# Values of two pairs of blocks at once in every second slot, three probability buffers, and SyncE's list with the token block at its head

### What does this kernel compute?

```python
def attention(query, key, value, ...):
    q, k, v = (proj(W, bias, x).reshape(b, HD, H, n) for ...)
    q, k = rotary(q), rotary(k)
    scores = jnp.einsum('bdhn,bdhm->bhnm', q, k) / np.float32(np.sqrt(HD))
    prob = jax.nn.softmax(scores, axis=-1)
    x = jnp.einsum('bhnm,bdhm->bdhn', prob, v)
    return jnp.einsum('oi,bin->bon', Wm, x.reshape(b, d_model, n)) + bm[None, :, None]

def ffn(x, ...):
    scores = jax.nn.sigmoid(jnp.einsum('ed,btd->bte', gate_w, x)) + gate_b
    weights, indices = jax.lax.top_k(scores, 4)
    weights = weights / weights.sum(-1, keepdims=True)
    shared_out = jax.nn.silu(x @ w1_shared) * (x @ w3_shared) @ w2_shared
    ...                     # per expert: silu((x @ w1) * (x @ w3)) @ w2
    return shared_out + routed_out

x = x + attention(layernorm(x), ctx, ctx)
x = x + ffn(layernorm(x))
```

### What was edited?

The values of a group of heads g, both halves c, are computed together in slots 2, 4 and 6 of the step and for the last group in slot 0 of the next step, with one semaphore count for each group. The probabilities get three buffers in place of two. The values' operand `vt` is packed at 9 columns for each head in place of 32; a matmul still reads 32 columns, those of the next heads among them, of which nothing is read later. The copies of the attention's output (`take_xo`) move to slot 5 and to slot 1 of the next step. SyncE's list in a step becomes: token block, maxima, split loads, split stores, context block, w13 slice. The block of ones comes from `rows` in place of `vt`; one conversion of the expert indices is dropped, and a small tensor lies elsewhere.

```diff
--- before.py
+++ after.py
@@ -49,6 +49,9 @@
 
 QSLOTS = 4
 CSLOTS = 5
+PSLOTS = 3
+VR = HD + 1
+VW = H * VR + 32 - VR + 1
 
 
 C_ID, C_U, C_IOTA, C_EOFF, C_J128 = 0, 128, 256, 272, 288
@@ -122,8 +124,8 @@
         qs = sb("qs", [P, QSLOTS, HG, N], F32R)
 
         values_at = here()
-        pt = sb("pt", [P, 2, HJ, N])
-        vt = sb("vt", [P, 2, NC, H, 32])
+        pt = sb("pt", [P, PSLOTS, HJ, N])
+        vt = sb("vt", [P, 2, NC, VW])
         ab = sb("ab", [P, 2, 2, N])
         hl = sb("hl", [P, 2, 2, N], F32R)
         rot = sb("rot", [P, 2, N])
@@ -165,10 +167,10 @@
         w13_hi, w2_lo, xtt = over(
             keys_at, values_at, ("w13_hi", [P, 2, E, 2 * HID], F32R), ("w2_lo", [P, 2, E, N], F32R),
             ("xtt", [P, 2, 2, 2 * P], F32R))
-        w2_hi, tril, padrow = over(
-            values_at, route_at, ("w2_hi", [P, 2, E, N], F32R), ("tril", [P, E, E], F32), ("padrow", [P, ROW], F32))
-        big, tab, h1, hu, hs, hst, ysb, xt, meta = over(
-            route_at, end_at, ("big", [P, E, E], F32), ("tab", [P, 10, E], F32),
+        w2_hi, padrow = over(
+            values_at, route_at, ("w2_hi", [P, 2, E, N], F32R), ("padrow", [P, ROW], F32))
+        tril, big, tab, h1, hu, hs, hst, ysb, xt, meta = over(
+            route_at, end_at, ("tril", [P, E, E], F32), ("big", [P, E, E], F32), ("tab", [P, 10, E], F32),
             ("h1", [P, 2, HID], F32), ("hu", [P, 2, HID], F32), ("hs", [P, 2, 2 * P], F32),
             ("hst", [P, 2, 3, P], F32R),
             ("ysb", [P, TS, N], F32), ("xt", [P, TS, N], F32), ("meta", [P, LT, ROW - N], F32))
@@ -309,8 +311,10 @@
 
         @block.sync
         def _(sp):
-            def load(b):
+            def load_x(b):
                 sp.dma_start(x_all[:, b, :], x[b]).then_inc(x_loaded[b % CSLOTS], 16)
+
+            def load_ctx(b):
                 if b >= CSLOTS:
                     sp.wait_ge(vt_ready, b - CSLOTS + 1)
                     sp.wait_ge(projk_ready, b - CSLOTS + 1)
@@ -350,34 +354,38 @@
                 sp.dma_start(qs[QK:QKM, q].rearrange("r g n -> r (g n)").bitcast(F32),
                              mstage[s].rearrange("j t a n -> (j t) (a n)")).then_inc(m_loaded[q], 16)
 
-            load(0)
+            load_x(0)
+            load_ctx(0)
             for dst, src in SMALL:
                 sp.dma_start(dst[:], src).then_inc(w_loaded, 16)
-            load(1)
-            load(2)
-
-            sp.wait_ge(fill_done, 3)
+            for b in (1, 2):
+                load_x(b)
+                load_ctx(b)
+
+            sp.wait_ge(fill_done, 4)
             sp.wait_ge(zero_done, 2)
-            ones = vt[0:2].rearrange("p s c h r -> p (s c h r)").rearrange("p (a n) -> p a n", n=N)
+            ones = rows[0:2].rearrange("p s k r -> p (s k r)")[:, 0:2 * HG * N].rearrange("p (a n) -> p a n", n=N)
             for q in range(0, QSLOTS, 2):
                 for j in range(HJ):
                     r = QK + 2 * j
                     sp.dma_start(kbd[r:r + 2, q:q + 2, :, j, :].rearrange("p q g n -> p (q g) n").bitcast(F32), ones)\
                         .then_inc(keyones, 16)
             for t in STEPS:
+                if t + 4 >= 3 and live(t + 4):
+                    load_x(t + 4)
+                if live(t - 1):
+                    load_max(t - 1)
                 if live(t + 1):
                     load_split(t + 1)
-                if live(t - 1):
-                    load_max(t - 1)
-                if t + 4 >= 3 and live(t + 4):
-                    load(t + 4)
                 if live(t + 2):
                     stage_split(t + 2)
+                if t + 4 >= 3 and live(t + 4):
+                    load_ctx(t + 4)
                 if live(t):
                     sp.dma_start(w13_lo[:, :, t, :].bitcast(F32), w13[:, :, t, :]).then_inc(w13_loaded, 16)
 
             sp.wait_ge(t_ready, 16 * B)
-            sp.wait_ge(pv_done, PAIRS * B)
+            sp.wait_ge(pv_done, HG * B)
             sp.dma_start(w2_lo[:].rearrange("p c e n -> p (c e n)").bitcast(F32), w2.rearrange("p c e n -> p (c e n)")).then_inc(w2_loaded, 16)
             pad(sp, PAD_SP, pad_stored)
             for i in range(2):
@@ -420,6 +428,7 @@
         def _(pool):
             for q in (0, 1):
                 pool.memset(kbd[:, q].rearrange("p g j n -> p (g j n)").bitcast(F32), 0.0).then_inc(fill_done, 1)
+            pool.memset(rows[:], 1.0).then_inc(fill_done, 1)
             pool.memset(vt[:], 1.0).then_inc(fill_done, 1)
 
             def normal(b, step, done):
@@ -506,13 +515,13 @@
                     v = 16 * b + 2 * p + hh
                     act.wait_ge(t_ready, v + 1)
                     pair = PAIRS * b + p
-                    if pair >= 2:
-                        act.wait_ge(pv_done, pair - 1)
-                    act.activation(pt[:, pair % 2, 2 * hh:2 * hh + 2, :].rearrange("p j n -> p (j n)"), t_ps[hh][:, :],
+                    if pair >= PSLOTS:
+                        act.wait_ge(pv_done, (pair - PSLOTS) // NC + 1)
+                    act.activation(pt[:, pair % PSLOTS, 2 * hh:2 * hh + 2, :].rearrange("p j n -> p (j n)"), t_ps[hh][:, :],
                                    ACT.Exp, scale=SCALE).then_inc(exp_done, 1)
 
             def take_xo(b, half):
-                act.wait_ge(pv_done, PAIRS * b + 4 * (half + 1))
+                act.wait_ge(pv_done, HG * b + 2 * (half + 1))
                 if b >= 1:
                     act.wait_ge(xot_ready, 2 * (b - 1) + half + 1)
                 act.activation(xo[:, 2 * half:2 * half + 2, :].rearrange("p g n -> p (g n)"), o_ps[half][:, :],
@@ -563,6 +572,8 @@
                     if p == 0 and live(t + 2):
                         take_ab(t + 2, 1)
                         take_ab(t + 2, 0)
+                    if p == 1 and live(t - 3):
+                        take_xo(t - 3, 1)
                     if p == 1 and live(t - 1):
                         nm_high(t - 1)
                     if p == 2 and live(t - 4):
@@ -573,7 +584,7 @@
                         gate(t - 4)
                     if p == 4 and live(t + 2):
                         high(t + 2)
-                    if p == 4 and live(t - 2):
+                    if p == 5 and live(t - 2):
                         take_xo(t - 2, 0)
                     if p == 6 and live(t - 4):
                         take_sht(t - 4)
@@ -583,8 +594,6 @@
                     if t == B + 3 and p in (2, 3, 6, 7):
                         for e in range(*{2: (0, 3), 3: (3, 6), 6: (6, 11), 7: (11, E)}[p]):
                             split_w2(e)
-                if live(t - 2):
-                    take_xo(t - 2, 1)
 
             pad(act, PAD_ACT, pad_stored)
 
@@ -685,16 +694,17 @@
                                        qs[0:QKM, b % QSLOTS, g, :], start=True, stop=True)
                     mm.then_inc(t_ready, 1)
 
-            def values(b, p):
-                g, c = p // NC, p % NC
-                pe.wait_ge(exp_done, 16 * b + 2 * p + 2)
-                if p % 4 == 0 and b >= 1:
-                    pe.wait_ge(xo_taken, 2 * (b - 1) + p // 4 + 1)
-                if p == 0:
+            def values(b, g):
+                pe.wait_ge(exp_done, 16 * b + 4 * g + 4)
+                if g % 2 == 0 and b >= 1:
+                    pe.wait_ge(xo_taken, 2 * (b - 1) + g // 2 + 1)
+                if g == 0:
                     pe.wait_ge(vt_taken, b + 1)
-                for j in range(HJ):
-                    mm = pe.matmul(bank(o_ps, g)[32 * j:32 * j + 32, :], vt[:, b % 2, c, g * HJ + j, :],
-                                   pt[:, (PAIRS * b + p) % 2, j, :], start=(c == 0), stop=(c == NC - 1))
+                for c in range(NC):
+                    for j in range(HJ):
+                        at = (g * HJ + j) * VR
+                        mm = pe.matmul(bank(o_ps, g)[32 * j:32 * j + 32, :], vt[:, b % 2, c, at:at + 32],
+                                       pt[:, (PAIRS * b + NC * g + c) % PSLOTS, j, :], start=(c == 0), stop=(c == NC - 1))
                 mm.then_inc(pv_done, 1)
 
             def turn_max(b):
@@ -802,8 +812,10 @@
                         pe.wait_ge(m_loaded[(t - 2) % QSLOTS], 16 * ((t - 2) // QSLOTS + 1))
                     if live(t - 2):
                         scores_t(t - 2, p)
-                        if p > 0:
-                            values(t - 2, p - 1)
+                        if p in (2, 4, 6):
+                            values(t - 2, p // 2 - 1)
+                    if p == 0 and live(t - 3):
+                        values(t - 3, HG - 1)
                     if p == 0 and live(t + 2):
                         project_q(t + 2)
                     if p == 1 and live(t - 1):
@@ -830,8 +842,6 @@
                         shared(t - 4)
                     if p == 7 and live(t + 3):
                         project_k(t + 3)
-                if live(t - 2):
-                    values(t - 2, PAIRS - 1)
             pe.wait_ge(plan_step, 19)
```

(19 more changed lines are left out.)

### What did one profiled run look like?

One profiled execution on the slowest core, in us unless ns is written; L12 is line 12 of the kernel. 1 busy time (PEld: TensorE's weight loads), 2 busy tenths in 40 slices (PEclk: granted clock), 3 DMA queues, 4 the chain that ended last, 5 costly groups with the idle time before them and its releaser, 6 DMA issues.

```text
span 665.7 us, 14162 instructions
## 1 busy us (share of the span) xinstructions
PE 542.6 (82%) x3618; PEld 392.7 (59%) x3618; DVE 475.4 (71%) x1326; ACT 343.3 (52%) x898; POOL 274.4 (41%) x299
## 2 busy tenths in 40 slices
PE   3158899999999999999998996408999999999600
PEld 2024556666566665666565663207899998998500
DVE  5056567787687787777885545896888788888577
ACT  1111366566467664666564676715666666666300
POOL 6533222465446553464423333431444444444400
PEclk9666699999799998999998998558999999999855
DMA  4135444354445544453443105263544444442097
GB/s 142 48 116 138 113 107 124 112 145 129 117 131 133 127 127 122 107 138 111 122 133 101 37 33 236 80 165 90 135 123 121 129 116 114 118 123 82 9 365 261
DMA packets 70261, 82.81 MB, mean 124 GB/s; under 512 B 19411, under 2 KB 61786, under 8 KB 70067
## 3 DMA queue, kind: packets, MB, share of 16 engines
q1 hardware_dynamic: 60067, 61.85, 33.1%
q0 software_dynamic: 7104, 17.39, 8.8%
q10 hardware_dynamic: 3024, 2.76, 1.3%
HBM read 47.67 MB, written 36.26 MB: 126 GB/s over the span
## 4 chain that ended last, share of the span: by engine, by line
PE 34%; DMA 33%; SPq 23%; DVE 4%; issue 4%; ACT 1%; POOL 1%; DVEq 0%; POOLq 0%; ACTq 0%
DMA stage<-hl 24%; PE t_ps L861 11%; SPq L327 8%; SPq L339 8%; PE m_ps L883 7%; DMA mstage<-nmt 4%; PE s_ps L850 4%; PE o_ps L873 3%; PE o_ps L696 2%; PE t_ps L684 2%; DMA out<-yo 2%; PE m_ps L752 1%; SPq L348 1%; DVE yh L1229 1%; SPq L313 1%
## 5 line engine op out<-in xcount | busy, mean ns | idle before, releaser
L934 DVE TENSOR_REDUCE nm<-s_ps 128x2 f32<-128x512 f32 x256 | 171.0, 681 | 74.5 <-PE s_ps L673 72.8
L511 ACT ACTIVATE pt<-t_ps 128x512 f32<-128x512 f32 x256 | 139.3, 599 | 66.7 <-PE t_ps L684 65.3
L673 PE MATMUL s_ps<-kbd,qs 96*128 96x512 f32 x256 | 109.2, 504 | 21.9 <-DMA kbd<-stage 16.1
L479 POOL DMA_INDIRECT ys<-ysb,meta x80 | 78.8, 985 | 111.2 <-DVE ysb L1206 109.0
L684 PE MATMUL t_ps<-qs,kbd 104*128 104x256 f32 x512 | 91.6, 298 | 12.1 <-ACT pt L511 7.0
L684 PEld LDWEIGHTS t_ps<-qs,kbd 104*128 104x128 f32 x512 | 78.6, 193 | 30.4 <-ACT pt L511 13.6
L696 PE MATMUL o_ps<-pt,vt 128*32 128x256 f32 x1024 | 83.9, 400 | 0.0
L861 PE MATMUL t_ps<-w_hi,xtt 128*128 x320 | 79.2, 329 | 0.0
L673 PEld LDWEIGHTS s_ps<-kbd,qs 96*128 96x128 f32 x256 | 47.6, 205 | 46.7 <-DMA kbd<-stage 18.1
L458 POOL DMA_INDIRECT xs<-rows,slotu x64 | 65.0, 1016 | 21.6 <-issue 17.5
L430 POOL TENSOR_SCALAR rstd<-mv 128x1 f32<-128x1 f32 x32 | 8.0, 250 | 149.7 <-DVE mv L977 94.4
(11 more groups left out here) (133 smaller groups left out, 1002.1 us busy)
## 6 DMA issues: line engine op xcount, KB each, us to landing
stage<-hl SPq DMA_DIRECT2D x96, 128.0 KB
xt<-xs SPq DMA_DIRECT2D x80, 128.0 KB
yg<-ys SPq DMA_DIRECT2D x16, 512.0 KB, 5.4
qs<-stage SPq DMA_DIRECT2D x16, 384.0 KB
kbd<-stage SPq DMA_DIRECT2D x64, 96.0 KB
w_lo<-w SPq DMA_DIRECT2D x16, 352.0 KB, 8.9
w_lo<-w SPq DMA_DIRECT2D x1, 4096.0 KB, 13.2
x_all<-x SPq DMA_DIRECT2D x16, 128.0 KB, 2.2
```

The costliest lines, as they stand in the source:

```text
L479: pool.indirect_dma_start(ys, bass.IndirectOffsetOnAxis(ap=meta[:, i % LT, 1:2].bitcast(U32), axis=0), ysb[:, i % TS, :], None, bounds_che ...
L511: act.activation(pt[:, pair % 2, 2 * hh:2 * hh + 2, :].rearrange("p j n -> p (j n)"), t_ps[hh][:, :], ACT.Exp, scale=SCALE).then_inc(exp_d ...
L673: mm = pe.matmul(s_ps[hh][:, :], qs[0:QK, b % QSLOTS, g, c * P:(c + 1) * P], kbd[0:QK, b % QSLOTS, g, 2 * hh:2 * hh + 2, :].rearrange("p j ...
L934: dve.tensor_reduce(nm[:, b % 2, at:at + HG * NC + 1:HG * NC], s_ps[hh][:, :].rearrange("p (j n) -> p j n", j=2), AX.X, ALU.max, negate=Tr ...
```

### What were the times without the change?

| What | Value |
| --- | --- |
| Time, median of 3 runs | 661.67 us (656.74 to 662.45) |
| Profiled execution, its own time | 667.7 us |
| Profiled execution, span | 665.7 us |
| TensorE (PE) busy, share of the span | 542.6 us, 82% |
| VectorE (DVE) busy | 475.4 us, 71% |
| ScalarE (ACT) busy | 343.3 us, 52% |
| GpSimd (POOL) busy | 274.4 us, 41% |
| SyncE's queue (q1), share of the DMA engines | 61.85 MB, 33.1% |
| Mean granted TensorE clock, share of full speed | 0.888 |

### What happened to the run time?

New time over old: 0.9705, so faster.

The kernel with the change takes 641.22 us (median of 4 runs, 640.26 to 641.68), the kernel before 660.87 us (4 runs, 656.74 to 662.45): a ratio of 0.9705, 95% interval 0.9674 to 0.9735, or 19.7 us less. The profiled execution took 640.26 us with a span of 638.4 us. The profiled execution of before (667.7 us) was slower than any timed run of that time, so the two traces differ by 27.3 us in span, more than the kernels do.

A forecast was written before the change was run, and what follows sets the result against it. SyncE's list was taken to bound the attention, then TensorE at about 20.2 us a step; 1.5 us saved in each of 15 steps, 23 us, other effects about cancelling, gave 639 us, range 620 to 657.

The forecast's parts named there:

- the list of SyncE paced the attention: Middle of the kernel, sixteen blocks through attention: SyncE's list sets the pace, no engine waited for within a turn of 21.7 us.
- one turn of 21.7 us: SyncE's list before: 10.6 us to the stores' landing, 3.3 split loads, 3.9 maxima and block loads, 3.9 issuing next stores.
- 1.5 us of the 3.9 us saved come back: SyncE's turn: maxima's trip and block loads (3.9 us) leave it; maxima queued behind staging and w13 slice return about 1.5 us.
- The turn of 19.3 us: SyncE's list after the change: 21.7 us, less 3.9 us removed, plus 1.5 us returned.
- TensorE takes over as the limit at about 20.2 us a step: Attention steps: with the list's turn at 19.3 us, TensorE, busy 48.54 us in 50, limits the step to about 20.2 us.
- the saving is 1.5 us in each of 15 steps, 23 us: Attention: each of 15 steps falls to about 20.2 us, saving 1.5 us, 23 us in all.
- the 1.4 us a step for which ScalarE waited: Before its high part ScalarE stood 16.7 us in 260 for the stores, delaying exponentials and TensorE; 1.4 us a step regained.
- joining the values brings little: TensorE's values in attention: they keep every column and lose only some changes between narrow and full tiles, so little gain.
- the third buffer pays for the later slot: Attention: the third probability buffer makes up for the values' later slot; no size given.

### Why was the prediction right?

The prediction was 639 us, in a range of 620 to 657; the kernel takes 641.22 us. What sped it up is SyncE's list. The new list alone brought the kernel before (662.32 us in the runs beside it) to 646.19 us; the rest of the change with the old list measured 664.29, no gain. With the new list in place the rest of the change, the joined values and the third buffer above all, brings the last 5 us.

- **That the list of SyncE paced the attention** was right. Before, SyncE waited only for its own transfers (83.4 us from 100 us to 340 us); nine of its turns averaged 22.1 us (132.93 to 331.59 us), where one turn of 21.7 us had been read. The two moves in the list were worth roughly equally much: with the joined values, the median went from 664.29 to 653.36 us when the context block went behind the stores and the token block to the head, and to 641.22 when the maxima went ahead of the split loads too. The four runs of the kernel between the two lie from 645.98 to 655.76 us, so the halves are rough.
- **That 1.5 us of the 3.9 us saved come back**, as the maxima queue behind the stores, was right in kind and rough in size. The wait for the landing of the maxima's stores grew from 1.3 to 3.0 us a turn. What counts in the turn is the way from the issue of the last staging store to that of the first split load. With the new list alone it is 11.1 us in three early turns in which SyncE waits at most 1.0 us for the maxima to be computed, against 8.4 us before: 2.7 us come back there. The turn of 19.3 us that followed was not seen in the middle steps, where TensorE holds the list back; those three early turns average 18.0 us, where before they took 19.7.
- **That TensorE takes over as the limit at about 20.2 us a step** was right: 20.43 us, with 67% of the whole chain on TensorE, where it was 34%. In the middle steps it is not quite alone: from 100 us to 340 us VectorE's maxima hold 9% of the chain.
- **That the saving is 1.5 us in each of 15 steps, 23 us** gave nearly the right sum (19.7 us), in part from other places. The 15 turns of the list began long before the first merge matmul, which runs once for each block, and that is not earlier at all (103.81 beside 103.65 us). The ten steps behind it lose 15.3 us, 1.5 us each as forecast, and the five last ones 10.9 us, 2.2 us each. These figures are from two traces that lie 27.3 us apart, more than the 19.7 us of the medians.
- **That TensorE's gain is the 1.4 us a step for which ScalarE waited** named the right wait, but not what it sets off. Three times in the trace of before, a wait of TensorE (1.16, 1.41 and 1.64 us) was followed by a fall of its clock to 1.2 GHz. With the new list, alone or with the rest, the traces have none from 100 to 380 us. The Trainium skill, in "TensorE: Matmul & The Clock Gate", section "HAM oscillation", says that waits for DMA between stretches of matmuls drop the clock and make the next stretch start slow, in its example waits of about 3 to 5 us; the trace agrees in that each fall stands at a wait, but the wait at the fall at 172 us is of 1.16 us only. The wait reached TensorE because ScalarE's high part, held until the stores landed (2.43 us, to 168.85 us), had the exponentials behind it. The Trainium skill says in "PSUM — Partial Sum Buffer", section "Engine vs sequencer instructions": "ScalarE/VectorE/GpSimdE queues are strict FIFO"; the trace agrees, as the exponentials start at 169.87 us, after the high part.
- **What the falls of the clock cost in the whole** is not shown. The two middle steps with a fall took 24.95 and 25.21 us, together 7.9 us more than two steps at the average of the other eight, 21.1 us. But the list sets the pace, and TensorE catches up with it: the steps right behind the first fall took 20.6 and 21.0 us, and the turns of the list around it 22.1 and 22.4 us, as elsewhere. Only behind the second fall is one turn longer, 24.4 us. So the list's pace of 22.1 us a turn explains the middle steps (21.9 us on average) with little left for the clock. How many falls the timed runs of before have is not known either.
- **That joining the values brings little** held in the middle steps, 20.43 beside 20.57 us with the new list alone. There TensorE's time for two groups of values fell from 2 x 0.57 to 1.00 us, but its waits for VectorE's maxima ahead of the next scores rose from 3.8 to 8.2 us in 240 us, which takes part of it back. It did not hold in the last five steps, which grow free of scores and maxima: 80.56 us with the rest of the change, 86.86 without. The last step alone fell from 15.49 to 12.85 us.
- **That the third buffer pays for the later slot** was right and worth 12.9 us: without it the kernel takes 654.14 us.

Open is the start. With the new list alone the first merge came at 100.38 us, 3.3 us earlier than before; the rest of the change made it later by 3.4 us with the new list (103.81) and by 4.9 us with the old one (108.52 beside 103.65). The joined values, the fills from GpSimd and the later copy of the attention's output all differ there, and none was tried by itself. The dropped conversion was not either.

### What carries over to other kernels?

An issuing engine that waits in its list for the landing of one transfer delays every transfer behind it: move into that wait whatever does not depend on it, and see from its own waits whether it then waits for the computing engines. When a step is paced by such a list, a busy share near 100% of another engine does not make that engine the limit: TensorE was shown busy for 48.54 of 50 us, and yet the change without its new list, in which joining the values takes 0.14 us of TensorE's time off each group, left the time where it was (664.29 us beside 662.32). Joining small groups of matmuls frees the buffers that they read later, so count the buffers with it: one more made a loss of 8 us into a gain of 5.

### What was not expected of the hardware?

- The clock of TensorE falls at short waits, but not at each. In the six traces, from 90 to 370 us, there are seven falls, each within a wait of TensorE of 0.95 to 1.65 us or at most 1.6 us behind its end; ten other waits of 0.91 to 1.39 us, one of them in the kernel after (1.15 us at 111 us), were followed by none, nor were the eleven of 0.80 us with two buffers. At the lower clock two score matmuls took 1.20 us in place of 0.71, and the two middle steps with a fall took 3.8 and 4.1 us more than the average of the others. The steps right behind them took 20.6 and 21.4 us.
- The kernel with the whole change but the split loads ahead of the maxima again spreads widely: 645.98, 652.77, 653.94 and 655.76 us, against 640.26 to 641.68 with the whole change. Its list is slower than TensorE by 0.7 us a step; whether the spread comes from that is not shown.
